# A Mamba layer with a SwiGLU block: other PSUM banks for the first chunk's dt, GpSimd converts the integer weights, the last norm changes place

### What does this kernel compute?

```python
x = _layernorm(x + mamba(x)); x = _layernorm(x + ffn(x))          # x is (4, 2048, 256), float32

# mamba: D_INNER 512, 16 states, dt rank 16
x_in, res = split(x @ W_in)
u = silu(causal_depthwise_conv(x_in, conv_w, conv_b))              # 4 taps
dt, B, C = split(u @ W_x, [16, 32])
delta = softplus(dt @ W_dt + b_dt)
h[t] = exp(delta[t] * A) * h[t-1] + delta[t] * B[t] * u[t]         # A = -exp(A_log), 16 states a channel
y[t] = sum_n h[t, n] * C[t, n] + u[t] * D
out = (y * silu(res)) @ W_out

# ffn: int32 weights, dequantized by 1/127
out = (silu(x @ wg.T) * (x @ wu.T)) @ wd.T                         # hidden size 768
```

### What was edited?

Three parts. In chunk 0, dt2 and dt3 are in the `y_upper` banks, and DVE takes the positive part and the addition in one operation; PE goes on to chunk 1's fills once xd is written and dt0 has been read. After the last step, ACT runs all sums before the norm of chunk 14, and PE makes the skip products of y2 and y3 ahead of the last transposes back. The weights are converted by POOL in nine pieces, at every second beat from 13 of step 0.

```diff
+CAST_AT, WEIGHT_PARTS = 13, 9
...
         def front_bank(c, name):
             if isinstance(c, int) and c == 0:
-                return (fill_banks + [ht_upper, ht_lower] + y_upper)[FIRST_AT[name] % FIRST_BANKS]
+                return (y_upper + fill_banks + [ht_upper, ht_lower])[FIRST_AT[name] % FIRST_BANKS]
...
+                    if front and i + later == 0:
+                        return
...
             dt_proj(0, "dt0", 0)
+            dt_proj(0, "dt1", 1)
             for n in range(PIECE):
                 first_b(n)
-            dt_proj(0, "dt1", 1)
             turn_c(0)
             for m in range(2, DB):
                 dt_proj(0, f"dt{m}", m)
-            for name in FIRST_FILLS[-FIRST_BANKS:]:
-                s, _, count = taken[name]
-                pe.wait_ge(s, count)
+            pe.wait_ge(xd_ready, 2)
+            pe.wait_ge(delta_ready, 1)
...
+            for beat in range(NH):
+                if state_due(BACK_AT[1], NCH, beat) == (LAST, NS - 1):
+                    pe.wait_ge(h_ready, NCH * NH)
+                    for k in range(LOWER):
+                        tail_skip(f"y{UPPER + k}", k)
+                turns(NCH, NCH % 2, beat, False, True)
...
-                        if not (isinstance(c, int) and c == 0 and m < PIECE):
+                        if c:
                             nc.scalar.activation(du[:, par, m, :], b[:, :], ACT.Relu).then_inc(relu_ready, 1)
...
-                    if first and beat in (12, 14, 16):
-                        cast((beat - 12) // 2)
...
             for beat in range(NH):
                 sums(NCH, NCH % 2, beat, False, True)
+
+            for beat in range(NH):
                 norms(NCH - 2, NCH % 2, NH + beat)
...
+            def cast(n, k):
+                if n == 0 and k == 0:
+                    pool.wait_ge(w_loaded, 16 * 4)
+                if n < 2:
+                    third = slice(k * (HID // 3), (k + 1) * (HID // 3))
+                    nc.gpsimd.tensor_copy((wg_s, wu_s)[n][:, :, third], integers(n)[:, :, third].bitcast(I32))\
+                        .then_inc(w_ready, 1)
+                else:
+                    third = slice(2 * k, 2 * k + 2)
+                    nc.gpsimd.tensor_scalar(wd_s[:, third, :], wd_s[:, third, :].bitcast(I32), W_SCALE, None, ALU.mult)\
+                        .then_inc(w_ready, 1)
...
                     times_b(i, par, beat)
+                    if first and CAST_AT <= beat < CAST_AT + 2 * WEIGHT_PARTS and (beat - CAST_AT) % 2 == 0:
+                        cast(*divmod((beat - CAST_AT) // 2, 3))
...
+            def first_u(m):
+                d = delta[:, 0, m, :]
+                dve.wait_ge(softplus_step, 3 * (m + 1))
+                nc.vector.scalar_tensor_tensor(out=d, in0=front_bank(0, f"dt{m}")[:, :], scalar=0.0, in1=d,
+                                               op0=ALU.max, op1=ALU.add).then_inc(delta_ready, 1)
+                dve.wait_ge(delta_ready, m + 1)
+                dve.wait_ge(conv_raw, FIRST_CONVS.index(m) + 1)
+                nc.vector.tensor_tensor(du[:, 0, m, :], d, u[:, 0, m, :], ALU.mult).then_inc(du_ready, 1)
...
             for n in range(PIECE):
                 dve.wait_ge(first_b_ready, n + 1)
                 nc.vector.tensor_copy(brep[:, 0, n, :], da[n][:, :]).then_inc(b_loaded[0], 8)
-                first_relu(n)
-            times_u(dve, nc.vector, 0, 0, 0)
+                if n == 0:
+                    first_u(0)
...
                     if first and beat + 1 < DB:
-                        times_u(dve, nc.vector, 0, 0, beat + 1)
+                        first_u(beat + 1)
                     scan(i, beat)
```

More of the change, by code:

```diff
@@ L294, in times_u @@
         def times_u(eng, unit, c, par, m):
-            if isinstance(c, int) and c == 0:
-                eng.wait_ge(conv_raw, FIRST_CONVS.index(m) + 1)
-            elif m == 0:
+            if m == 0:
                 eng.wait_ge(u_ready, c)
             d = delta[:, par, m, :]
-            eng.wait_ge(relu_ready, c * DB + m + 1)
+            eng.wait_ge(relu_ready, (c - 1) * DB + m + 1)
             eng.wait_ge(softplus_step, (c * DB + m + 1) * 3)
@@ L783, in step @@
                     pe.wait_ge(w_loaded, 16 * 4)
-                    pe.wait_ge(w_ready, 3)
+                    pe.wait_ge(w_ready, WEIGHT_PARTS)
                 for beat in range(NH):
@@ L791, in _, with tail_skip @@
             steps(step)
-            for beat in range(NH):
-                turns(NCH, NCH % 2, beat, False, True)
-            def tail_turn_y(name, k):
+            def tail_skip(name, k):
                 for m in range(DB):
@@ L799, in tail_turn_y @@
                                      start=(m == 0), stop=False, skip_group_check=True)
+            for beat in range(NH):
[4 more added lines that the diff above has]
+                turns(NCH, NCH % 2, beat, False, True)
+            def tail_turn_y(name, k):
                 pe.wait_ge(acc_done, NCH * NSUM - (LOWER - 1 - k))
@@ L892, in read_front @@
                         if isinstance(c, int) and c == 1 and m == 0:
-                            act.wait_ge(w_ready, 2)
+                            act.wait_ge(w_ready, 6)
                         after(act, lower_done, (c - 2) * DP + m // 2 + 1)
@@ L1061, in sums @@
                         begin_sum(i, par, k)
[L1063 to L1070, removed]
             for g in range(GROUPS):
```

### What did one profiled run look like?

How to read it: one execution, slowest core, us unless ns; L and a number is a source line. 1 busy time by engine, 2 the same in 40 slices (tenths; PEclk the granted TensorE clock), 3 DMA queues, 4 the chain that set the end, 5 groups by cost and what they waited for, 6 DMA issues and landing times.

```text
span 1877.0 us, 32488 instructions
## 1 busy us (share of the span) xinstructions
PE 1722.7 (92%) x10128; PEld 1294.4 (69%) x10128; DVE 1706.9 (91%) x1960; ACT 1642.0 (87%) x2774; POOL 1646.2 (88%) x1620
## 2 busy tenths in 40 slices
PE   7879899998989999898998989999898998988788
PEld 3546676776767677676776767677676776767677
DVE  4988999999999999999999999999999999999994
ACT  4897998989899898998989899898998989898774
POOL 3889799898999989899898999989899898989970
PEclk9999999999999999999999999999999999999899
DMA  7313114041231313214141231313214141221100
GB/s 234 113 46 118 64 57 146 35 147 50 87 113 67 126 47 128 76 57 146 36 146 58 90 112 59 124 46 133 71 57 146 35 148 56 101 92 35 57 23 24
DMA packets 82107, 164.56 MB, mean 88 GB/s; under 512 B 10369, under 2 KB 28033, under 8 KB 81938
## 3 DMA queue, kind: packets, MB, share of 16 engines
q1 hardware_dynamic: 80498, 160.90, 25.0%
q10 hardware_dynamic: 1440, 1.58, 0.3%
HBM read 87.47 MB, written 8.91 MB: 51 GB/s over the span
## 4 chain that ended last, share of the span: by engine, by line
PE 66%; ACT 22%; POOL 5%; issue 5%; DVE 2%; DMA 0%; DVEq 0%; SPq 0%; ACTq 0%; POOLq 0%
PE fill L519 11%; PE ht_upper L694 9%; PE ht_lower L694 9%; PE y_upper L719 8%; PE fill L634 8%; PE fill L603 5%; PE fill L624 5%; ACT da L1036 4%; POOL dbu L1178 4%; ACT gt L1045 3%; PE fill L534 3%; ACT L1135 2%; ACT L1124 2%; PE fill L573 2%; ACT kb L932 2%
## 5 line engine op out<-in xcount | busy, mean ns | idle before, releaser
L1178 POOL TENSOR_TENSOR dbu<-du,brep 128x512 f32<-128x512 f32 x1024 | 1313.2, 1310 | 167.6 <-DVE h L1338 142.6
L1338 DVE TENSOR_TENSOR_SCAN h<-da,carry,dbu 128x512 f32<-128x512 f32 x960 | 1188.4, 1271 | 98.4 <-ACT da L1036 94.9
L1036 ACT ACTIVATE da<-delta,a_s 128x512 f32<-128x512 f32 x960 | 655.5, 689 | 90.2 <-DVE h L1338 83.8
L1045 ACT ACTIVATE gt<-ht_upper,ct 128x512 f32<-128x512 f32 x512 | 348.8, 681 | 64.0 <-PE ht_upper L694 57.2
L694 PE MATMUL ht_upper<-ident,h 128*128 128x128 f32 x2048 | 319.4, 280 | 67.7 <-DVE h L1338 55.9
L694 PEld LDWEIGHTS ht_upper<-ident,h 128*128 128x128 f32 x2048 | 247.6, 143 | 184.8 <-DVE h L1338 100.1
L1350 DVE SCALAR_TENSOR_TENSOR acc<-ht_lower,ct,acc 128x512 f32<-128x512 f32 x480 | 349.3, 728 | 24.2 <-PE ht_lower L694 24.2
L694 PE MATMUL ht_lower<-ident,h 128*128 128x128 f32 x2048 | 318.6, 279 | 38.3 <-DVE acc L1350 34.0
L719 PE MATMUL y_upper<-ident,gt 128*128 128x128 f32 x2048 | 317.8, 279 | 1.8 <-ACT gt L1045 1.8
L694 PEld LDWEIGHTS ht_lower<-ident,h 128*128 128x128 f32 x2048 | 245.8, 144 | 100.8 <-issue 48.9
L719 PEld LDWEIGHTS y_upper<-ident,gt 128*128 128x128 f32 x2048 | 246.9, 144 | 74.7 <-ACT gt L1045 39.9
(11 more groups left out here) (193 smaller groups left out, 1878.5 us busy)
## 6 DMA issues: line engine op xcount, KB each, us to landing
brep<-b_rows SPq DMA_DIRECT2D x127, 512.0 KB, 3.7
xs<-xin SPq DMA_DIRECT2D x242, 256.0 KB, 2.5
xr<-x SPq DMA_DIRECT2D x16, 512.0 KB, 4.3
xt_s<-x_t SPq DMA_DIRECT2D x15, 512.0 KB, 5.1
out<-xr SPq DMA_DIRECT2D x15, 512.0 KB, 3.9
win_s<-w_in SPq DMA_DIRECT2D x2, 512.0 KB, 5.1
h<-xin SPq DMA_DIRECT2D x4, 256.0 KB, 3.8
h<-xin ACTq DMA_DIRECT2D x4, 256.0 KB, 4.5
```

Source lines behind the costliest of these rows:

```text
L1036: nc.scalar.activation(dst[:, :], delta[:, par, m, :], ACT.Exp, scale=a_s[:, m, n:n + 1])\
L1045: nc.scalar.activation(gt[:, (n * UPPER + k) % GT, :], ht_upper[:, :], ACT.Copy, scale=ct[:, par, k, n:n + 1])\
L1178: nc.gpsimd.tensor_tensor(dbu[:, beat % DBU, :], du[:, par, m, :], brep[:, n // PIECE % 2, n % PIECE, :], ALU.mult).then_inc(dbu_ready, 1)
L1338: nc.vector.tensor_tensor_scan(h[:, n % 2, m, 0:T], da[beat % 2][:, :] if slot is None else da_ahead[:, slot, :], dbu[:, beat % DBU, :], c ...
```

### How long did it take before?

| what | before |
|---|---|
| time, median of 3 | 1875.53 us (1874.55 to 1875.80) |
| profiled execution: its time / its span | 1878.86 us / 1877.0 us |
| mean granted TensorE clock | 0.972 of full speed |
| busy: PE, DVE, ACT, POOL | 92%, 91%, 87%, 88% of the span |
| chain that ended last: PE, ACT, POOL, issue, DVE | 66%, 22%, 5%, 5%, 2% |
| POOL dbu, 128x512, x1024 | 1313.2 us, 1310 ns each |
| DVE scan h, 128x512, x960 (da) | 1188.4 us, 1271 ns each |

### What happened to the run time?

About level: a run takes 0.27% less time than it did.

The changed kernel takes 1871.33 us (median of 20 executions, 1867.60 to 1874.08) against 1875.53 us (20 executions, 1873.42 to 1882.08). The ratio is 0.9973, 95% interval 0.9967 to 0.9980: 0.27% faster, or 5.1 us by the ratio (3.8 to 6.2 us) and 4.2 us by the medians. The forecast was 1871.2 us with 1868.4 to 1875.0.

A forecast was written before the change was run, and what follows sets the result against it. The prediction took the chain of scans, fed by ACT's exponential and POOL's dbu, to set the end in the touched stretches. Head 3.6, casts -1.0 and tail 1.7 sum to 4.3 us off 1875.5: 1871.2 us, range 1868.4 to 1875.0.

The forecast's parts named there:

- The waits of the scans for chunk 1's fills: Head: held banks start fills at 37.08 us and scans idle 0.74 and 1.86 us; starting near 32 us gains 2.6 us.
- the second idle: Head: the scans' 1.86 us idle, read as late exponentials too, since ACT's xin copy at 45.19 us stands ahead.
- The shorter first step: Head: dt1 directly after dt0, one fused DVE operation, two fewer such operations on ACT; 1.0 us gained on the chain.
- The casts: Step 0: conversions on POOL cost about 1.7 us, about 0.7 comes back from ACT; net 1.0 us lost.
- The price of one: Casts on POOL: each 128x512 cast estimated at 0.9 to 1.1 us, two in four beats.
- the ring of four dbu: Casts on POOL: hides about 3.3 of the 5 us that POOL lacks over 18 beats.
- ACT's share: Casts taken off ACT, where they gave DVE idle of 0.48 us once and traces elsewhere: about 0.7 us back.
- The tail: After the last step: weighing goes first and skip products fill PE's 1.75 us idle; 1.7 us gained.
- The path to slower: Each cast costs POOL 1.3 us or more, scans held back 6 us, half the head's gain lost: 1876.5 us; slower 0.04.

### Why was the prediction right?

The forecast was a gain of 4.3 us, to 1871.2 us; the medians give 4.2 us, to 1871.33, and the ratio of 0.9973 gives 5.1 us (3.8 to 6.2). The main cause is the head: chunk 1's first fills (the PE passes that project its input, whose results xin ACT copies out between exponentials) no longer hold up the scans, and the softplus chain of chunk 0, from dt to delta, is shorter. Together they bring the scan of beat 6 (a beat is one of the 64 scans of a step) 3.5 us forward, counted from ACT's write of xd (the tensor that dt, B and C of chunk 0 are taken from), and beat 31 is still 3.5 us forward (57.7 instead of 61.2 us). With the head alone undone the kernel took 1874.08 us, 2.75 us more than the changed one. The second cause is the tail, 1.6 us. That the medians meet the forecast to 0.1 us is luck: the term for the casts was off by about 1 us, and the mechanism told for the largest term was half of the real one.

**The waits of the scans for chunk 1's fills, forecast 2.6 us.** The size was at or somewhat under the forecast: with the old softplus chain kept and only the early fills allowed, beat 6 came 2.43 us before its place in the kernel before, and 1.58 us before its place in the changed kernel with the head undone. Those two have the same head; in the one trace the half clock over the fills lasted longer. The prediction's reading that the second idle, too, was a late exponential, though its row names POOL, was right: the dbu of that scan had ended 3.0 us before it started, the exponential 0.04 us before. The mechanism was told only in part. The prediction had the fills late because their banks were held, and took a start at 32 us as the cure. With the early start taken out of the changed kernel again (fills at 36.15 us), beat 6 did not move back at all and the time was 1871.71 us. With the old head and its late start (37.36 us), but 44 useless transposes in PE's idle ahead of the fills, it came 1.74 us sooner than with the old head alone, and the kernel took 1871.29 us instead of 1874.08. What those have in common is the granted clock: full, 2.4 GHz, over the fills, twelve passes in 5.39 us. In the kernel before, PE idled 4.87 us ahead of the fills, the window from 37 to 40 us shows a granted clock of 0.50, 1.2 GHz, and the passes took 8.07 us. The loss needed both, fills that start late and fills at half clock. The change removed the late start: a half clock still came behind the next idle of PE (2.55 us; granted clock 0.60 from 40 to 43 us), but by then two of the four xin results lay in their banks, ACT waited for none of them, and DVE's idle in those beats was 0.25 and 0.67 us instead of 0.74 and 1.86. The section "Part 1: The HAM clock gate" of the Trainium skill's page "TensorE: Matmul & The Clock Gate" says that the throttled state is the default and that activity releases it. The traces agree in that the clock was 0.50 after 4.87 us of idle and 1.00 with the idle filled. After 3.52 us of idle it was still 1.00 in the one execution that was profiled, so the length of the last idle alone does not tell which clock the fills get.

**The shorter first step, forecast 1.0 us.** The first scan came 1.10 us earlier, and with early fills in both kernels the old and the new chain are 1.07 us apart at beat 6 and 1.35 at beat 31. By the traces this was right; the time does not show it, as the kernel with the old chain and the early fills took 1870.11 us (ratio 0.9970, 0.9960 to 0.9981), no longer than the changed one.

**The casts, forecast a net loss of 1.0 us.** This is the term that was mis-sized. With the casts back on ACT the kernel took 1871.44 us (0.9975, 0.9965 to 0.9985), which can't tell 1.0 us from nothing; the traces can. The price of one was taken as 0.9 to 1.1 us for all nine; six take 0.60 and three, which also multiply, 1.50 us, 8.1 us in sum, which is at the low end of the estimate. What differed was what POOL's load did. During the six short ones POOL needs 6.4 us for four beats (four dbu 5.0, two conversions 1.2, a carry copy 0.2), little over DVE's 6.0, and the ring of four dbu hid it fully, while ACT's share, forecast as 0.7 us back, measured 0.75. During the three long ones it needs 8.2 us, and the seven beats from 24 took 0 to 1.2 us longer than the 10.83 us without POOL's casts, where 1.7 us had been forecast. The net is between 0.75 us won and 0.4 lost. Which it is depends on the head: POOL has no idle from its fourth dbu to beyond beat 31, and in the five kernels that have its casts and whose fills are not both late and at half clock, its dbu ends 0.09 us before the scan of beat 31. That scan comes at 57.7 us after the write of xd with the new softplus chain and at 59.1 with the old one, wherever beat 6 was. So the prediction had the right path, POOL holding the scans, and too high a price for it; and it left out that this path caps what the head can win.

**The tail, forecast 1.7 us.** With the tail alone undone the stretch from the last scan to the end grew from 44.42 to 46.05 us, PE's hole of 1.75 us was back, and the kernel took 1872.98 us, 1.65 us more. 1.6 us, right.

**The sum.** By the traces the head and the casts bring beat 31 forward by 3.5 us, and the tail gives 1.6: 5.1 us, as the ratio has it. The forecast of 4.3 was lower by about the casts' 1.0. How much of the 3.5 is the head's is open to 1.6 us: with the head undone and the casts still on POOL, beat 31 is 1.9 us behind the changed kernel, and the rest is the casts' 0.75 and the half clock that lasted 0.85 us less in that trace than in the kernel before.

**The path to slower**, conversions at a dbu's 1.3 us that hold the scans back by 6 us, did not come: only three cost more than that, and the first six cost half.

### What carries over to other kernels?

When an engine that feeds the critical chain waits for TensorE, read the granted clock over those matmuls before blaming their start: here the same late fills were harmless at full clock and cost 1.7 us at beat 6 at half clock, and some useless transposes in the idle did as much there as moving banks. Follow a gain to the next place where another engine sets the pace: of those 1.7 us only 0.6 were left at beat 31, because POOL had no idle. When the profiled executions of two kernels differ by more than their medians, align them by an operation that both run in the same order, and strike out what lies where the diff has nothing. Before giving a queue more work, price each form of the operation by itself, and compare what it needs in a few beats with what its consumer needs; a ring of buffers hides a short excess and not a long one.

### What did the runs show of the hardware that was not expected?

POOL converts 128x512 int32 to fp32r in 0.60 us as a copy, and int32 to f32 with a factor in 1.50 us, although the factor needs no second tensor (the two also differ in the output type, which was not tried apart); its f32 128x512 product of two tensors takes 1.25 us in the same stretch.

In all eight traces the half clock came back near beat 35 of every step from 1 to 14, while PE was 94% busy (416.9 of 442 us in the kernel before from 258 us on, mean granted clock 0.97). On the fills at the start of step 1 it fell in some traces and not in others. There beats 0 to 4 took 7.58 and 7.61 us in two kernels that did not meet it, and 9.24 to 10.38 us in six that did.
